# Attention kernel with softmax rows: the reciprocals of the row sums written 64 wide and turned by transposes

### What does this kernel compute?

```python
q = x @ wq.T + bq
k = (x @ wk.T + bk) * scaling
v = x @ wv.T + bv
lepe = conv_general_dilated(v, lepe_w, 5x5 depthwise) + lepe_b
qr = theta_shift(qh, sin, cos); kr = theta_shift(kh, sin, cos)   # rotations, per head
qk = jnp.einsum('bnld,bnmd->bnlm', qr, kr) + mask
attn = jax.nn.softmax(qk, axis=-1)
out = jnp.einsum('bnlm,bnmd->bnld', attn, vr)                    # divided by the row sums here
return (out + lepe) @ wo.T + bo
```

### What was edited?

VectorE writes each reciprocal 64 times side by side into `inv_sb` (128 rows x 256), and TensorE transposes that in two blocks of 128 x 128 in place of four matmuls by the identity. `inverse(g)` now also waits until the group before has used `inv_sb`, and stands later in VectorE's list: at the end of the same iteration, behind `attended`, the convolution taps and the statistics for the next image. `rowrec` is gone.

```diff
-        rowrec = sb("rowrec", [P, NQ], fp32)
...
                     pe.wait_ge(s_rec, t * NG + (g + 1))
                     for u in range(2):
-                        for h in range(2):
-                            at = NG * g + 2 * u + h
-                            mm = nc.tensor.matmul(pv[h * HD:(h + 1) * HD, 1, u * P:(u + 1) * P],
-                                                  rowrec[:, at:at + 1].to_broadcast([P, HD]), ident[:],
-                                                  start=True, stop=True)
+                        mm = nc.tensor.transpose(pv[:, 1, u * P:(u + 1) * P], inv_sb[:, u * P:(u + 1) * P], ident[:])
                     mm.then_inc(s_pv, 1)
...
                 def inverse(g):
                     dve.wait_ge(s_exp, t * NQ + NG * (g + 1) + FREE)
-                    nc.vector.reciprocal(rowrec[:, NG * g:NG * g + NG], rowsum[:, NG * g:NG * g + NG]).then_inc(s_rec, 1)
+                    dve.wait_ge(s_att, t * NG + g + FREE)
+                    nc.vector.reciprocal(inv_sb[:].rearrange("p (i c) -> p i c", c=HD),
+                                         rowsum[:, NG * g:NG * g + NG].unsqueeze(2).to_broadcast([P, NG, HD])
+                                         ).then_inc(s_rec, 1)
...
                 for i in range(NQ + 5):
-                    if i >= LAG + 3 and (i - LAG - 3) % NG == 0 and i < NQ + 2:
-                        inverse((i - LAG - 3) // NG)
...
+                    if i >= LAG + 3 and (i - LAG - 3) % NG == 0 and i < NQ + 2:
+                        inverse((i - LAG - 3) // NG)
                     for n in range(1 if last else 2):
                         if i == (16 if last else 7 + 5 * n):
                             rotate_cos(t + 1, n)
```

### What does the profiler show before the change?

One profiled execution on the slowest core, in us unless ns is written; L12 is line 12 of the kernel. 1 busy time (PEld: TensorE's weight loads), 2 busy tenths in 40 slices (PEclk: granted clock), 3 DMA queues, 4 the chain that ended last, 5 costly groups with the idle time before them and its releaser, 6 DMA issues.

```text
span 4140.4 us, 75237 instructions
## 1 busy us (share of the span) xinstructions
PE 3871.4 (94%) x24632; PEld 2257.3 (55%) x24632; DVE 3160.7 (76%) x3300; ACT 2962.0 (72%) x3947; POOL 2245.6 (54%) x972
## 2 busy tenths in 40 slices
PE   3999999999999999999899998999999999999998
PEld 1555545555455554555545555555545555555554
DVE  4788848888488884988758886688866888578883
ACT  3787848788487874888757876578756878478783
POOL 2565635655365663656535665456554666456553
PEclk9999999999999999999999999999999999999999
DMA  7555545555455545555455554555635555355553
GB/s 271 193 172 182 185 139 188 169 177 190 145 174 177 179 162 169 178 174 172 167 170 172 183 174 154 176 183 171 197 131 176 184 174 203 122 193 172 181 186 110
DMA packets 223008, 721.89 MB, mean 174 GB/s; under 512 B 31168, under 2 KB 31424, under 8 KB 218560
## 3 DMA queue, kind: packets, MB, share of 16 engines
q1 hardware_dynamic: 213952, 684.41, 50.5%
q0 software_dynamic: 8832, 34.61, 2.1%
HBM read 555.84 MB, written 34.60 MB: 143 GB/s over the span
## 4 chain that ended last, share of the span: by engine, by line
PE 65%; issue 10%; DMA 6%; ACT 6%; DVE 6%; POOL 4%; DVEq 0%; SPq 0%; ACTq 0%; POOLq 0%
PE pj L704 22%; PE ps L739 11%; PE pv L757 11%; PE pt L747 10%; PE ps L813 9%; DMA mask_sb<-mask_in 6%; POOL dw_all L544 4%; DVE kq L836 3%; ACT p_turned L610 2%; DVE ps L914 2%; PE pv L765 1%; PE ps L716 1%; ACT kq_hi L582 1%; ACT prob L643 1%; DVE neg_max L914 1%
## 5 line engine op out<-in xcount | busy, mean ns | idle before, releaser
L544 POOL TENSOR_TENSOR dw_all<-dw_all,tap 128x1024 f32<-128x1024 f32 x576 | 1443.7, 2506 | 890.2 <-ACT tap L624 879.9
L704 PE MATMUL pj<-xraw,w_sb 128*128 128x512 f16 x5292 | 1278.2, 382 | 56.8 <-DMA w_sb<-w_scr 40.3
L914 DVE CUSTOM_DVE_ANT_0 ps<-ps,mask_sb 128x1024 f32<-128x1024 f32 x768 | 940.3, 1224 | 367.7 <-PE ps L739 314.9
L880 DVE SCALAR_TENSOR_TENSOR dw<-v_pad,dw_cols,dw 128x1024 f32<-128x1024 f32 x480 | 1080.0, 2250 | 1.7
L610 ACT ACTIVATE p_turned<-pt 128x1024 f32<-128x1024 f32 x768 | 785.9, 1023 | 305.9 <-PE pt L747 304.2
L643 ACT ACTIVATE prob<-ps,neg_max 128x1024 f32<-128x1024 f32 x768 | 855.3, 1114 | 200.5 <-DVE neg_max L914 199.6
L747 PE MATMUL pt<-ident,prob 128*128 128x128 f32 x6144 | 810.0, 276 | 92.5 <-ACT p_turned L610 92.5
L747 PEld LDWEIGHTS pt<-ident,prob 128*128 128x128 f32 x6144 | 725.7, 143 | 258.7 <-issue 124.9
L704 PEld LDWEIGHTS pj<-xraw,w_sb 128*128 128x128 f16 x5292 | 489.1, 98 | 645.4 <-issue 155.7
L757 PE MATMUL pv<-p_turned,v_nat 128*64 128x256 f32 x6144 | 780.3, 391 | 28.6 <-ACT p_turned L610 28.6
L624 ACT ACTIVATE tap<-v_pad,dw_cols 128x1024 f32<-128x1024 f32 x672 | 788.2, 1174 | 22.1 <-POOL dw_all L544 21.1
(11 more groups left out here) (70 smaller groups left out, 2767.7 us busy)
## 6 DMA issues: line engine op xcount, KB each, us to landing
mask_sb<-mask_in SPq DMA_DIRECT2D x768, 512.0 KB, 3.3
kq_swap<-kq SPq DMA_DIRECT2D x196, 256.0 KB, 2.4
w_sb<-w_scr SPq DMA_DIRECT2D x50, 768.0 KB, 4.4
xraw<-xt_in SPq DMA_DIRECT2D x18, 1536.0 KB, 8.8
k_hihi<-kq_hi SPq DMA_DIRECT2D x196, 128.0 KB, 2.3
k_lolo<-kq_lo SPq DMA_DIRECT2D x196, 128.0 KB, 2.4
x_res<-xt_in SPq DMA_DIRECT2D x96, 256.0 KB, 2.9
out_t<-out_sb POOLq DMA_DIRECT2D x96, 256.0 KB, 3.0
```

The lines of the kernel that those rows point to most:

```text
L544: nc.gpsimd.tensor_tensor(dw_all[:], tap[:, 0] if k == 1 else dw_all[:], dw[:] if k == DW_AT else tap[:, n % 2], ALU.add).then_inc(s_add, 1)
L704: mm = nc.tensor.matmul(pj[:], w_sb[:, n, k, s, :], xn[:, k, m, h * HALF:(h + 1) * HALF], start=(y == 0), stop=(y == PER - 1))
L880: ins = nc.vector.scalar_tensor_tensor(image, src, dw_cols[:, w:w + 1], image, ALU.mult, ALU.add)
L914: nc.vector.tensor_tensor_reduce(out=ps[:, i % 2].rearrange("p a n -> p (a n)"), in0=ps[:, i % 2].rearrange("p a n -> p (a n)"), in1=mask_ ...
```

### What were the times without the change?

| | before |
|---|---|
| median of 3 executions | 4145.11 us (4145.0 to 4145.99) |
| profiled execution, its span | 4142.06 us, 4140.4 us |
| granted TensorE clock, mean | 0.987 |
| TensorE matmuls (PE) busy | 3871.4 us (94%) |
| VectorE (DVE) busy | 3160.7 us (76%) |
| ScalarE (ACT) busy | 2962.0 us (72%) |
| GpSimd (POOL) busy | 2245.6 us (54%) |
| chain of waits that ended last | PE 65%, issue 10%, DMA 6%, ACT 6%, DVE 6%, POOL 4% |

### What was expected?

TensorE, busy 94% of the span, was taken to bound the kernel where the change acts. 4145 less 45 plus 6 gave 4106 us; some cost from VectorE's extra work made it 4112 us, range 4094 to 4138.

### Did it help?

Change in run time: +0.64%.

The changed kernel is slower: 4171.58 us (4165.31 to 4174.26, 6 executions) against 4144.39 us before (4139.76 to 4145.99, 6 executions). The ratio is 1.0064, 95% interval 1.0051 to 1.0077.

The account below looks back on a forecast made before the run.

Parts of the forecast that it names:

- pricing the wide reciprocal by the 256-wide product: VectorE, each group: the reciprocal grows from 0.17 us to perhaps the 256-wide product's 0.42 us, about 48 us over the run.
- It has slack in most slots, so I count none of it directly.: VectorE's extra work of about 48 us has slack in most slots; none counted directly, though some cost in tighter slots.
- The saving: TensorE, end of each group: two transposes replace eight passes, saving 0.31 us; three groups of four leave 45 us.
- the price of two transposes: TensorE, end of each group: two transposes take about 0.23 us, from eight fp32 transposes in 0.93 us.
- one group in four would lose its saving to the wait for turned probabilities: Ordinary steps, shortly after the second group: TensorE's wait for ScalarE swallows that group's saving, leaving 45 of 60 us.
- The late place: Last group of a step: reciprocal just in time, but about 0.8 us late in each image's first step, costing 6 us.
- The other side that the prediction named: Every step's end: late reciprocal stalls TensorE about 1.2 us, 58 us against 45 saved, ending about 4158 us; slower 0.09.

### Why was the prediction wrong?

The forecast was 4112 us and faster; the kernel takes 4171.58 us.

**The main cause is the reciprocal of 256 columns on VectorE, which takes 1742 ns and not the 0.42 us that was assumed.** With the two transposes, the late place and a reciprocal of only 4 columns the kernel took 4128.34 us; with 256 columns it takes 4171.58 us. That one difference costs 43 us (50 us by the ratios to the kernel before, measured beside each) and turns a gain into a loss. With the four matmuls by the identity in place of the transposes, both at the late place, the same widening took the kernel from 4153.11 to 4191.91 us, 39 us. (In the kernel with 4 columns the second head of a pair is given the first head's reciprocals: other values, the same instructions.)

**The step that failed: pricing the wide reciprocal by the 256-wide product.** The prediction let it grow from 0.17 us "to perhaps that of the 256-wide product, 0.42 us". The forecast used one row of a reciprocal, of 4 columns, and a single row that narrow tells the fixed time of an instruction and nothing of what a column costs. The trace of the kernel before held a second, of 6 columns. From the views by line, the two before and, last, one of the useless reciprocals that are told below:

```profile
L887 DVE RECIPROCAL rowrec<-rowsum 128x4 f32<-128x4 f32 x192 | 31.9, 166 | 0.0
...
L186 DVE RECIPROCAL rs<-sd 128x6 f32<-128x6 f32 x9 | 1.6, 181 | 0.0
```

```profile
L891 DVE RECIPROCAL filler<-rowsum 128x112 f32<-128x112 f32 x384 | 320.7, 835 | 6.5
```

Two more columns took 15 ns more; by that slope 256 columns take about 2.1 us, an estimate from two narrow rows, but far nearer than 0.42 us. Later three widths were measured: about 165 ns for 4 columns, 838 ns for 112, 1741 ns for 256. That is 6.2 to 6.3 ns for each further column ((838 - 165)/108, (1741 - 165)/252). The addition of mask and minimum, by comparison, does 1024 columns in 1224 ns, at most 1.2 ns for each. So the change added 1.58 us of VectorE time in each of 192 groups, 303 us, six times the 48 us of the forecast. VectorE's busy time as a whole rose by 210 us only, because others of its operations took less (the convolution taps 1011.8 us in place of 1080.0 us); why they did was not tested. The Trainium skill, "VectorE: DVE Perf Modes", section "First, the fixed hardware budget", describes the reciprocal as an iterative divide with a repeat count of 8; the five-fold price of a column in this case's traces agrees in direction.

**The step that hung on it: "It has slack in most slots, so I count none of it directly."** VectorE was busy 76% of the span, but the row maxima, which ScalarE and then TensorE need, stand in the same list in order. With 1.7 us of useless reciprocals per group added to the kernel before, early in the list, it took 4246.53 us, 103 us more. In the changed kernel the long operation stands behind the row maxima of its own iteration and costs less, but it still shows in two ways, and here they are against the kernel with the short reciprocal at the same place. TensorE's idle time (span less busy) is 17.9 us longer: its waits for the reciprocal are 26.6 us in place of 2.6 us, for turned probabilities 105.3 us in place of 95.6 us, and some other waits shrink. Its busy time is 25.5 us longer with the same instructions, and the granted clock is 0.977 in place of 0.982 (0.978 and 0.984 as means of all their executions). A mean clock lower by 0.005 is 21 us of full-speed time over 4170 us, so by this estimate most of that longer busy time is clock.

**What the prediction left out altogether: the clock.** The same stretch of a step, before and after, in the view by windows (length, then busy us of PE, PEld, DVE, ACT and POOL with their counts, the granted clock, share and rate of DMA), each with rows of TensorE's timeline:

```profile
1966.00:1974.00 8.00, 5.97 (x50) 3.69 (x47) 7.96 (x9) 6.91 (x11) 2.49 (x1) 1.00 0.90 210
```

```profile
1968.16 1.07 PE L747 MATMUL pt<-ident,prob 128*128 128x128 f32 x8 [1.70 <-ACT p_turned L610]
...
1969.15 1.08 PE L757 MATMUL pv<-p_turned,v_nat 128*64 128x256 f32 x8
...
1969.85 0.58 PEld L765 LDWEIGHTS pv<-ident,rowrec 128*64 128x64 f32 x8
1970.07 0.61 PE L765 MATMUL pv<-ident,rowrec 128*64 128x128 f32 x8
...
1970.61 1.04 PE L704 MATMUL pj<-xraw,w_sb 128*128 128x512 f16 x4
```

```profile
1980.00:1988.00 8.00, 6.00 (x34) 3.63 (x33) 7.33 (x8) 5.67 (x10) 2.46 (x1) 0.79 0.90 208
```

```profile
1982.10 1.22 PE L746 MATMUL pt<-ident,prob 128*128 128x128 f32 x8 [2.00 <-ACT p_turned L609]
...
1983.24 1.97 PE L756 MATMUL pv<-p_turned,v_nat 128*64 128x256 f32 x8
```

The first two blocks are the kernel before, the others the changed one. Before, TensorE waited 1.70 us here and stayed at full clock, 2.4 GHz. In the changed kernel it waited 2.00 us, the clock fell to 1.2 GHz for a part of the stretch (from 1983 to 1986 the granted clock was 0.50), and the eight passes of the values took 1.97 us; before they took 1.08 us. TensorE's rows count 34 matmuls in the same 8 us, and 50 before; six of the difference are the two transposes in place of eight passes. The Trainium skill, "TensorE: Matmul & The Clock Gate", section "What's actually happening", has two states of the clock and lets recent activity choose between them; these rows agree. Not every such wait is followed by a drop. The wait stands in all 40 steps that are not the last of an image: about 1.70 us in the kernel before, where none was followed by a stretch at 1.2 GHz, and about 2.0 us in the changed kernel, where 14 were. The kernel before had low stretches elsewhere (107 us in all, 196 us in the changed kernel). Nor is the wide reciprocal alone enough: with the four matmuls by the identity beside it the granted clock was 0.983. What decides was not tested.

**The saving: mechanism right, size too large.** The forecast was 0.31 us a group, three groups in four, 45 us. With the transposes alone, nothing written wide and nothing moved, the kernel took 4118.75 us beside 4147.4 us, 29 us less. TensorE's busy time fell by 32.3 us, 0.17 us for each of 192 groups. (This kernel, too, gives the second head the first head's reciprocals.) The mis-sized term is the price of two transposes, taken from a row of eight back to back. The group's last product and the two transposes, in the kernel with the short reciprocal at the late place:

```profile
1951.68 1.08 PE L757 MATMUL pv<-p_turned,v_nat 128*64 128x256 f32 x8
1952.70 0.19 PEld L764 LDWEIGHTS pv<-ident,rowrec 128*128 128x128 f32 x2 [0.39 <-issue]
...
1952.97 1.03 PE L704 MATMUL pj<-xraw,w_sb 128*128 128x512 f16 x4
```

From the start of the product to the next projection it is 1.29 us here; the same piece before took 1.46 us (1969.15 to 1970.61 in the rows above). The transposes themselves take 0.27 us in place of the forecast 0.23, and they start 1.02 us after the product does, where the passes before started after 0.92 us: the load of the first transpose's weights begins only as the transposes start (1952.70), while the load for the passes began 0.22 us ahead of them (1969.85 and 1970.07). So 0.17 us is left, not 0.31. That one group in four would lose its saving to the wait for turned probabilities came out: with the transposes alone that wait grew from about 1.70 to about 1.88 us in each of the 40 steps, by one group's saving, and from 92.5 to 101.1 us in all.

**The late place: near in size, not in kind.** Forecast were 6 us, from TensorE waiting in the first step of each image. With the place alone changed the kernel took 4153.11 us beside 4143.22 us, ratio 1.002 (1.001 to 1.003). The direct waits were only 2.0 us. In the profiled executions TensorE was not idle longer (266.8 us against 269.0 us) but busy longer (3884.4 us against 3871.4 us). The mean clock of all executions of that set was 0.9842 against 0.9855, about 5 us by the estimate above, so the clock can be about half of the loss. Why the place moves the clock stays open.

**The other side that the prediction named** was a late reciprocal that stalls TensorE by 1.2 us at every step's end, 4158 us. The direction was right, and the mechanism was there in part: TensorE waited for it at the last group of 27 of the 48 steps, 26.6 us in all and not 58. It hangs on the same mispriced step: with 1.74 us in place of 0.42, the forecast's own schedule (statistics over at 1976.31) has the reciprocal ready at 1978.05, 0.85 us after TensorE wants it at 1977.2, and in 19 ordinary steps TensorE waited about 0.82 us. Another 21 us or so were lost in clock, which this account did not have.

**What stays open.** Putting the 4-wide reciprocal and a copy in place of the wide reciprocal gave 4148.15 us. Against the same kernel without any wide write (4128.34 us) the copy costs about 20 us with a mean of 666 ns. Of its 127.9 us on VectorE, 57 us are 192 times the median of 295 ns, and 71 us stand in the 84 stretched cases; how the 20 us divide between the two wasn't separated. A kernel that spreads both heads' reciprocals without a wide write, and so could keep the 29 us, wasn't run.

### What carries over to other kernels?

Price an operation by a row of the same operation at a comparable width. A single narrow row leaves its time per column unknown, and a product of the wanted width is no stand-in; look for a second row of another width anywhere in the trace, as two give a first slope. Compute an expensive function on the few values that differ, and let the operand of the next instruction repeat the result. Before counting extra work on an engine as slack, look at what stands behind it in that engine's list and who waits for that; and where TensorE's waits get longer, count the clock as well as the wait.

### What did the runs show of the hardware that was not expected?

- A reciprocal on VectorE took about 6.3 ns for each column beyond the first few, five times a column of the addition with minimum. Over 192 instances of 256 columns it stayed within 1727 and 1755 ns.
- A copy of 256 columns from SBUF to SBUF took 295 ns in the median and up to 2253 ns. The Trainium skill, "SBUF — State Buffer", section "Who interferes with whom", says that VectorE in a two-port mode and GpSimd block each other for a whole instruction, while a VectorE instruction outside those modes with at most one SBUF input doesn't contend. The trace agrees: the 84 copies that began while a GpSimd instruction was running all ended about 0.15 us after it, and none of the other 108 took over 0.30 us, while all 192 wide reciprocals overlapped a GpSimd instruction and none was stretched. Which mode the copy ran in no trace shows, and no run here took GpSimd's work away.
- Between the short and the wide reciprocal, with the same instructions on TensorE, its mean granted clock went from 0.982 to 0.977, by the estimate above about half of what the kernel lost. With the four matmuls by the identity the same widening took it from 0.985 to 0.983.
- Two transposes of 128 columns behind a product of 64-column weights took 0.27 us, but began 1.02 us after the product did, where passes with 64-column weights began after 0.92 us.
